# Sums, opening and attention of a graph attention layer joined into one block, first row masked during the sums, and the node GRU reordered

**Profiler page.** One profiled execution on the slowest core, in us unless ns is written; L12 is line 12 of the kernel. 1 busy time (PEld: TensorE's weight loads), 2 busy tenths in 40 slices (PEclk: granted clock), 3 DMA queues, 4 the chain that ended last, 5 costly groups with the idle time before them and its releaser, 6 DMA issues. The chain is left out here.

```text
span 2749.2 us, 56120 instructions
## 1 busy us (share of the span) xinstructions
PE 2533.4 (92%) x23341; PEld 2434.8 (89%) x23341; DVE 1609.7 (59%) x2395; ACT 1296.4 (47%) x1429; POOL 730.5 (27%) x920
## 2 busy tenths in 40 slices
PE   4889889998679999999999996679999999999999
PEld 3889879996379999999999994379999999999999
DVE  5884423334689999999999974434444442001434
ACT  4673130002668888888888872245555551000000
POOL 2552000003165656666565611420000000000000
PEclk8999979998889999999999998789999999999999
DMA  9595457676334343433434313033343346878885
GB/s 373 222 341 204 163 220 262 259 265 232 122 116 165 125 185 125 164 145 143 167 125 185 126 64 133 31 154 130 146 153 141 134 153 245 294 290 302 299 302 193
DMA packets 58384, 522.09 MB, mean 190 GB/s; under 512 B 8320, under 2 KB 18080, under 8 KB 27808
## 3 DMA queue, kind: packets, MB, share of 16 engines
q1 hardware_dynamic: 53664, 518.47, 50.7%
q10 hardware_dynamic: 4608, 2.10, 0.3%
HBM read 509.91 MB, written 10.63 MB: 189 GB/s over the span
## 5 line engine op out<-in xcount | busy, mean ns | idle before, releaser
L1215 PE MATMUL banks<-hW,region 128*128 128x128 f32 x6144 | 771.7, 279 | 0.0
L1215 PEld LDWEIGHTS banks<-hW,region 128*128 128x128 f32 x6144 | 719.2, 193 | 0.0
L1162 DVE SCALAR_TENSOR_TENSOR region<-banks,region 128x1024 f32<-128x1024 f32 x384 | 452.1, 1215 | 25.9 <-ACT banks L1254 23.5
L1254 ACT ACTIVATE banks<-banks 128x1024 f32<-128x1024 f32 x384 | 382.1, 1007 | 118.0 <-PE banks L1205 116.6
L875 POOL TENSOR_SCALAR row<-row 128x1024 f32<-128x1024 f32 x128 | 358.9, 2813 | 271.9 <-DMA row<-in_adj_dram 266.5
L843 DVE CUSTOM_DVE_ANT_0 region<-row,ebc 128x4096 f32<-128x4096 f32 x96 | 424.2, 4419 | 0.2 <-DVE row L834 0.2
L853 ACT ACTIVATE region<-region,stats 128x4096 f32<-128x4096 f32 x96 | 355.5, 3703 | 0.0
L1859 DVE TENSOR_TENSOR wgt<-expd,blk 128x1024 f32<-128x1024 f32 x128 | 156.8, 1225 | 254.8 <-ACT expd L1742 229.8
L1205 PE MATMUL banks<-mrow,prow 128*128 128x128 bf16 x3072 | 236.4, 220 | 39.9 <-DVE region L1162 29.4
L1614 PE MATMUL banks<-xw_ones,wgt 128*128 128x129 f32 x2048 | 257.2, 278 | 3.3 <-DVE wgt L1859 3.3
L1603 PE MATMUL banks<-xhT 128*128 (+1 forms) x2048 | 251.6, 276 | 0.0
(11 more groups left out here) (262 smaller groups left out, 2539.2 us busy)
## 6 DMA issues: line engine op xcount, KB each, us to landing
blk<-in_adjT_blk_dram SPq DMA_DIRECT2D x64, 2048.0 KB, 7.8
region<-in_adjT_blk_dram SPq DMA_DIRECT2D x58, 2048.0 KB, 7.8
row<-in_adj_dram SPq DMA_DIRECT2D x32, 2048.0 KB, 9.3
blk<-in_adj_cols_dram SPq DMA_DIRECT2D x32, 2048.0 KB, 7.7
ebc<-in_adjT_blk_dram SPq DMA_DIRECT2D x27, 2048.0 KB, 7.8
row<-in_adjT_blk_dram SPq DMA_DIRECT2D x7, 2048.0 KB, 10.0
hW<-in_adjT_blk_dram SPq DMA_DIRECT2D x3, 2048.0 KB, 13.7
ebc<-e_spill SPq DMA_DIRECT2D x3, 2048.0 KB, 12.5
```

Of the source, the lines that this page charges most:

```text
L1162: nc.vector.scalar_tensor_tensor(out=wgt[q % WGT][:, :], in0=ps[:, 2 * (q % BANKS):2 * (q % BANKS) + 2, :] .rearrange("p a c -> p (a c)"), ...
L1215: last = nc.tensor.matmul(ps[:, 6 + u, h * D:(h + 1) * D], wgt[q % WGT][:, k * P:(k + 1) * P], hW[:, (j * HEADS + h) * D:(j * HEADS + h + ...
L1254: nc.scalar.activation(at, at, ACT.Exp).then_inc(s_r, 1)
```

**Old kernel.**

| what | value |
|---|---|
| median of 3 runs | 2752.18 us (2748.99 to 2753.23) |
| the profiled execution | 2750.96 us, its span 2749.2 us, mean granted clock of TensorE 0.962 |
| TensorE matmul (PE) busy | 2533.4 us, 92% of the span |
| VectorE (DVE) busy | 1609.7 us, 59% |
| ScalarE (ACT) busy | 1296.4 us, 47% |
| GpSimd (POOL) busy | 730.5 us, 27% |

**Reference program.**

```python
def _L1_gnn_ref(h, node_adj, edge_adj, gat_W, gat_a, edge_..., node_...):
    def _gru_cell(x, hstate, Wih, Whh, bih, bhh):
        gi = x @ Wih.T + bih
        gh = hstate @ Whh.T + bhh
        ir, iz, inn = jnp.split(gi, 3, axis=1)
        hr, hz, hn = jnp.split(gh, 3, axis=1)
        r = sigmoid(ir + hr)
        z = sigmoid(iz + hz)
        n = jnp.tanh(inn + r * hn)
        return (1.0 - z) * n + z * hstate
    def _gat_head(h, node_adj, edge_adj, W, a):
        hW = h @ W
        hp = (node_adj > 0) @ hW
        hm = (node_adj < 0) @ hW
        e_plus = leaky_relu(jnp.concatenate([hp, hm], axis=1) @ a, ALPHA)[:, 0]
        e_minus = leaky_relu(jnp.concatenate([hm, hp], axis=1) @ a, ALPHA)[:, 0]
        att = jnp.where(edge_adj > 0, e_plus[None, :], NEG_INF)
        att = jnp.where(edge_adj < 0, e_minus[None, :], att)
        return (softmax(att, axis=1) * edge_adj) @ hW
    # node_adj_norm and edge_adj_norm are adj with a zero diagonal; dn, de the diagonals
    node_support = node_adj_norm @ h
    edge_output = _gru_cell(node_support, h, edge_Wih, ...)
    edge_support = mean of _gat_head over 3 heads
    node_output = _gru_cell(edge_support, h, node_Wih, ...)
    return de[:, None] * edge_output + dn[:, None] * node_output

x = _layernorm(x + _L0_gnn_ref(x, adj, ...))
x = _layernorm(x + _L1_gnn_ref(x, adj, adj, ...))
x = _layernorm(x + _L2_gnn_ref(x, adj, ...))   # cosine attention, W2 and a bias
x = _layernorm(x + _L3_gnn_ref(x, ..., adj, ...))
```

**Modification.** The three blocks of the second layer become one, so engines no longer meet between sums, opening and attention; waits on semaphores take the place of the meetings. The load of row 0 is issued behind the last load of the sums, and GpSimd masks it while they run; row 1 is loaded as soon as the scores are ready, ahead of the broadcast score rows. In the opening the score transposes stand within the second last product (after 20 of 32 matmuls), the first row's scores go ahead of the first candidate, three hidden groups are kept instead of two, and the GRU has two buffers for its hidden part. 1024 instead of 2048 columns of the first attention tile are loaded early. In the node GRU, TensorE takes the gates of group q first, then the output's transposes, then the unit vectors; their weighting, and GpSimd's normalising of the group, come one step later. The diff is shown without changes of indentation alone, with lines left out at "...".

```diff
-        self.tr, self.hb, self.tz, self.n = work
+        self.tr, self.tz, self.n = work[:3]
+        self.hb = work[3:]
...
         act.wait_ge(self.s_h, q + 1)
-        if q >= 1:
-            act.wait_ge(self.s_o, q)
-        nc.scalar.activation(self.hb, ps[:, 1, :], ACT.Identity, bias=self.bias[:, 3:4]).then_inc(self.s_hb, 1)
+        if q >= 2:
+            act.wait_ge(self.s_o, q - 1)
+        nc.scalar.activation(self.hb[q % 2], ps[:, 1, :], ACT.Identity, bias=self.bias[:, 3:4]).then_inc(self.s_hb, 1)
     def last_tanh(self, act, q):
         act.wait_ge(self.s_z, q + 1)
+        if q >= 1:
+            act.wait_ge(self.s_c, 3 * q)
         nc.scalar.activation(self.tz, ps[:, 2, :], ACT.Tanh, scale=0.5, bias=self.bias[:, 1:2]).then_inc(self.s_tz, 1)
...
         dve.wait_ge(self.s_i, q + 1)
-        nc.vector.scalar_tensor_tensor(out=self.n, in0=self.hb, scalar=0.5, in1=ps[:, 3, :], op0=ALU.mult,
+        if q >= 1:
+            dve.wait_ge(self.s_o, q)
+        nc.vector.scalar_tensor_tensor(out=self.n, in0=self.hb[q % 2], scalar=0.5, in1=ps[:, 3, :], op0=ALU.mult,
...
+                def first_row(signed):
+                    if signed:
+                        sp.wait_ge(s_pn, NT)
+                    sp.dma_start(row[:, 0:N], adj[0:P, :]).then_inc(s_row[0], 16)
+                either_way(sp, load, then=first_row)
+            def sums_vector(dve):
...
-            braw, bias = masked[:, HALF + 1792:HALF + 1798], masked[:, HALF + 1800:HALF + 1804]
-            work = [chunks[:, HALF + i * 512:HALF + (i + 1) * 512] for i in range(4)]
+            FIRST = 1024
+            hid = [masked[:, FIRST + 512 + i * 512:FIRST + 1024 + i * 512] for i in range(3)]
+            rest = masked[:, FIRST + 2048:]
+            wih, whh = rest[:, 0:384], rest[:, 384:768]
+            braw, bias = rest[:, 768:774], rest[:, 776:780]
+            work = [chunks[:, HALF + i * 512:HALF + (i + 1) * 512] for i in range(4)] + [masked[:, FIRST:FIRST + 512]]
             def ns_group(q):
                 return nsT[:, q * 512:(q + 1) * 512]
-            edge = Gru("edge", ns_group, lambda q: hid[q % 2], wih, whh, bias, work, ns_group)
+            edge = Gru("edge", ns_group, lambda q: hid[q % 3], wih, whh, bias, work, ns_group)
...
-                @block.sync
-                def _(sp):
+            def open_sync(sp):
+                sp.wait_ge(s_pn, NT)
                 sp.dma_start(wih, t_in["edge_WihT"]).then_inc(s_in, 16)
                 sp.dma_start(whh, t_in["edge_WhhT"]).then_inc(s_in, 16)
-                    sp.dma_start(braw, t_in["edge_b"].rearrange("a (k p) -> p (a k)", p=P), allow_slow_non_contiguous=True).then_inc(s_in, 16)
+                sp.dma_start(braw, t_in["edge_b"].rearrange("a (k p) -> p (a k)", p=P),
+                             allow_slow_non_contiguous=True).then_inc(s_in, 16)
                 def hidden(q):
-                        sp.dma_start(hid[q % 2], xT_dram[:, q * 512:(q + 1) * 512]).then_inc(s_hid[q % 2], 16)
-                    hidden(0)
-                    hidden(1)
-                    sp.dma_start(row[:, 0:N], adj[0:P, :]).then_inc(s_row[0], 16)
+                    sp.dma_start(hid[q % 3], xT_dram[:, q * 512:(q + 1) * 512]).then_inc(s_hid[q % 3], 16)
+                for q in range(3):
+                    hidden(q)
+                sp.wait_ge(s_esc, 1)
+                sp.dma_start(row[:, N:2 * N], adj[P:2 * P, :]).then_inc(s_row[1], 16)
                 sp.wait_ge(s_ec, 2)
-                    for s in range(3):
+                for s in (2, 0, 1):
                     sp.dma_start(e_dram[s * HEADS:(s + 1) * HEADS, :].rearrange("h (t p) -> (h t) p", p=P),
-                                     e_rows[0:HEADS * NT, s * P:(s + 1) * P]).then_inc(s_wr, 16)
-                    sp.wait_ge(s_wr, 48)
+                                 e_rows[0:HEADS * NT, s * P:(s + 1) * P]).then_inc(s_wr[s // 2], 16)
+                sp.wait_ge(s_wr[1], 16)
                 for h in range(HEADS):
-                        if h >= RING - TAIL:
                     sp.wait_ge(s_ns, NT - RING + h + 1)
                     sp.dma_start(ebc[:, h * N:(h + 1) * N],
                                  e_dram[2 * HEADS + h:2 * HEADS + h + 1, :]
                                  .broadcast_to([P, N])).then_inc(s_ebc[h], 16)
-                    sp.dma_start(row[:, N:2 * N], adj[P:2 * P, :]).then_inc(s_row[1], 16)
-                    sp.dma_start(blk[0][:, 0:HALF], adjT[0][:, 0:HALF]).then_inc(s_at[0], 16)
+                sp.dma_start(blk[0][:, 0:FIRST], adjT[0][:, 0:FIRST]).then_inc(s_at[0], 16)
                 for q in range(GROUPS):
                     sp.wait_ge(edge.s_o, q + 1)
                     sp.dma_start(edge_dram[:, q * 512:(q + 1) * 512], ns_group(q)).then_inc(s_dn, 16)
-                        if q + 2 < GROUPS:
-                            hidden(q + 2)
-                    sp.dma_start(blk[0][:, HALF:], adjT[0][:, HALF:]).then_inc(s_rest, 16)
+                    if q + 3 < GROUPS:
+                        hidden(q + 3)
+                sp.dma_start(blk[0][:, FIRST:], adjT[0][:, FIRST:]).then_inc(s_rest, 16)
                 sp.wait_ge(s_dn, 16 * GROUPS)
                 sp.dma_start(blk[1][:, :], adjT[1]).then_inc(s_at[1], 16)
-                @block.gpsimd
...
-                @block.tensor
-                def _(pe):
+            def open_tensor(pe):
+                BREAK = 20
                 for n in range(TAIL):
                     t = NT - TAIL + n
-                        ns_product(pe, t, t % RING, 4 + n)
                     if n == 0:
+                        ns_product(pe, t, t % RING, 4, 0, BREAK)
                         pe.wait_ge(s_esc, 1)
                         nc.tensor.transpose(ps[0:HEADS * NT, 6, 0:P], esc[:, 0:HEADS * NT], ident[:, :])
                         nc.tensor.transpose(ps[0:HEADS * NT, 6, P:2 * P], esc[:, HEADS * NT:], ident[:, :])\
                             .then_inc(s_row_e, 1)
                         pe.wait_ge(s_ends, 1)
                         nc.tensor.transpose(ps[0:2 * HEADS, 7, 0:P], ends, ident[:, :]).then_inc(s_endsT, 1)
+                        ns_product(pe, t, t % RING, 4, BREAK)
                         pe.wait_ge(s_all, 1)
                         nc.tensor.matmul(ps[:, 7, 0:2 * HEADS], every[0:2 * HEADS, :],
-                                     ident[0:2 * HEADS, 0:2 * HEADS], start=True, stop=True).then_inc(s_same, 1)
+                                         ident[0:2 * HEADS, 0:2 * HEADS], start=True, stop=True)\
+                            .then_inc(s_same, 1)
+                    else:
+                        ns_product(pe, t, t % RING, 4 + n)
                 pe.wait_ge(s_in, 48)
                 pe.wait_ge(s_nsr, NT)
                 for q in range(GROUPS):
-                        pe.wait_ge(s_hid[q % 2], 16 * (q // 2 + 1))
+                    pe.wait_ge(s_hid[q % 3], 16 * (q // 3 + 1))
                     edge.gates(pe, q)
                     if q == 0:
                         pe.wait_ge(s_e, HEADS)
...
                                     ps[:, 4 + k, :].bitcast(BF16)[:, n * P:(n + 1) * P],
                                     pcol[:, t * P:(t + 1) * P], identb[:, :])
                             last.then_inc(s_pt, 1)
+                    if q == 5:
                         pe.wait_ge(s_init, 1)
                         pe.wait_ge(s_prow, 4)
                         turn_max(pe, 0, 0)
...
+                    if q < len(EARLY):
+                        t, h = EARLY[q]
+                        row_sum(act, t, t, h)
+                    if q == 5:
+                        max_row(act, 0, 0)
                     if q == 0:
-                            act.wait_ge(s_wr, 48)
+                        act.wait_ge(s_wr[0], 32)
+                        act.wait_ge(s_wr[1], 16)
                         for k in range(4):
                             act.wait_ge(s_pt, k + 1)
                             nc.scalar.copy(prow[:, k * CH:(k + 1) * CH],
                                            ps[:, 4 + k, :].bitcast(BF16)[:, 0:CH]).then_inc(s_prow, 1)
-                        if 2 <= q < 2 + len(EARLY):
-                            t, h = EARLY[q - 2]
-                            row_sum(act, t, t, h)
-                    max_row(act, 0, 0)
...
-                        dve.wait_ge(s_hid[q % 2], 16 * (q // 2 + 1))
-                        edge.candidate(dve, q)
-                        if 1 <= q <= len(EARLY):
-                            t, h = EARLY[q - 1]
+                def early(n):
+                    t, h = EARLY[n]
                     if h == 0:
                         row_diagonal(dve, t, t)
                     if t == 0:
...
                             dve.wait_ge(s_ns, NT)
                     row_ready(dve, t, h)
                     row_scores(t, t, h)
+                early(0)
+                for q in range(GROUPS):
+                    edge.candidate(dve, q)
+                    if q + 1 < len(EARLY):
```

(215 more changed lines are left out.)

538 lines of the change are left out of this document (231 added, 307 removed).

**Effect.** The kernel now needs 1.6% less time.

The changed kernel takes 2706.28 us, median of four runs (2704.87 to 2707.20), against 2751.20 us; the ratio is 0.9836, 95% interval 0.9819 to 0.9853. The profiled execution took 2706.54 us, with a span of 2704.7 us.

| stretch | before, us | after, us | difference |
|---|---|---|---|
| start to the end of the edge GRU | 741.26 | 728.54 | -12.7 |
| from there to the diagonal of row 2 | 27.44 | 28.88 | +1.4 |
| from there to the first gates of the node GRU | 922.71 | 924.70 | +2.0 |
| first gates to the first weighted sum of the cosine layer | 131.74 | 96.48 | -35.3 |
| the rest | 926.05 | 926.10 | 0.0 |

The account below looks back on a forecast made before the run. The prediction took chains of small steps across engines to bound the kernel where the change acts, TensorE elsewhere. 2752 less 33 (node GRU) less 15 (opening) gave 2704 us, within 2686 to 2726.

Parts of the forecast that it names:

- Node steps: Node GRU, steps three to seven: VectorE's 6.71 us idle per step nearly vanishes, leaving 9.35; 33 us less in all.
- perhaps 3 us behind step seven: Node GRU, end after step seven: GpSimd's roots come ahead of its normalising, perhaps 3 us gained.
- The opening: Opening, up to the edge GRU's end: that end, at 741.26 us before, comes 17 us earlier.
- 3.6 us for the meeting of the engines: Opening, before the second last product: joining the blocks removes a meeting of 3.58 us, counted as 3.6.
- 7 for an earlier first candidate: Opening: the first candidate, at 671.46 before, starts earlier as scores and product no longer wait for each other; about 7 us.
- 6 for shorter steps: Opening, edge GRU: gates and hidden loads ahead bring its end about 6 us earlier.
- the next gate: Row 2's mask, 27.4 us after the edge GRU's end: unchanged but for 1.5 us back, so 15 us gained.
- The way to slower: Attention tiles in the joined block: worse phase of row masks and scores, 2 us in each of 30, 60 us, hence 2764.

**Why the prediction was right, and where a step missed.**

**The main cause.** In the node GRU stage TensorE transposed the unit vectors (the normalised rows for the cosine layer) of an earlier group before it took the next group's gates. These unit vectors are VectorE's last work in a step, so the gates, ScalarE's tanh and VectorE's next candidate (the `n` of the GRU) stood in line behind it, and VectorE idled 31.5 us over five steps. With the gates first the same five steps take 46.7 us instead of 78.2. With that one order put back the kernel took 2730.42 us against 2706.28: 24 us. With the whole node stage put back it took 2737.50 us: 31 us of the 45 come from the node stage. The traces before and after say 35.3 us for the stage, and 33.4 for the stage put back; executions of one kernel lie 2 to 9 us apart, so a few us between these figures say nothing.

**Node steps: 33 us forecast, about 35 in the traces; that the step length agrees is luck.** The forecast took the idle time of one step, 6.71 us, times five, which left a step of 9.35 us, "about VectorE's own work", and it added perhaps 3 us behind step seven. The five idle times were 31.5 us, not 33.6. The steps measured 7.68, 8.49, 10.19, 10.19 and 10.19 us, 9.35 on average, but not for the reason given. VectorE's own work is 7.55 us a step: with three quarters of the normalising left out on GpSimd the steps fell to that, and the kernel to 2694.26 us. The 9.35 us still held two smaller waits for TensorE, 1.8 us a step (5.8 and 3.0 us over five), which went as well; and GpSimd, whose roots and normalising fill each late step almost without a gap, put 1.8 back (8.9 us over five, 2.64 in each of the last three). The forecast had named GpSimd as almost as loaded as VectorE; it was the more loaded one, 10.19 us against 7.55. Behind step seven, from its unit vectors to the first weighted sum of the cosine layer, 28.0 us became 25.5.

**The opening: 17 us forecast for the end of the edge GRU, 12.7 measured. This is the step that failed.** It was put together from 3.6 us for the meeting of the engines, 7 for an earlier first candidate and 6 for shorter steps.

- The 3.6 us for the meeting were wrong. With three blocks and two meetings again the kernel took 2704.21 us, no more than the joined one. TensorE idled at that place 3.58 us with a meeting and 5.08 us without: in the joined kernel the time goes to its own load of the flag that tells signed weights and the jump over the code skipped for them, for with the skipped variant placed first it was zero. VectorE did start on the scores 4.3 us earlier without the meeting (638.33 against 642.63), but nothing that counts waited for it. A wait that ends at a block's end need not be a wait for the other engines.
- The 7 us for an earlier start were wrong too: the first candidate moved from 671.46 to 668.72. ScalarE's first tanh started 5.1 us earlier (665.00 against 670.07), but the first score row now stands ahead of the candidate, and the rows that it reads left for memory no earlier. TensorE transposed the scores 2.9 us earlier (649.38 against 652.29), in the middle of a product; ScalarE, however, still copies that whole product first, and took the scores at 652.75 against 652.71, so that the store of the score rows went out at 653.32 against 653.28. VectorE, done with its level comparisons, waited 2.58 us for the broadcast rows to be loaded back. With TensorE's idle time gone (the skipped variant first) the store went out 3.9 us earlier and the first candidate came 3.0 us earlier, at 665.71. No run moved ScalarE's copy alone, so what that would give is not shown.
- The steps gained more than the 6 us: 10.0 us from first candidate to end (69.8 to 59.8). One score row of 4.42 us lies ahead of them now; the second buffer of the hidden part is worth 3.2 us of it by the trace of the kernel in which only that was undone (2712.16 us); the remainder, some 2.4 us, was not tested.

**What the next gate takes.** The attention goes on when GpSimd has masked row 2 of the adjacency. The forecast held the distance from the edge GRU's end to that mask at 27.4 us, with 1.5 us more for the longer load ahead of it. It went from 27.44 to 28.88 us. So 15 us were expected past this gate and 11.3 came.

**The way to slower** that the forecast named was a worse phase of row masks and scores in the 32 attention tiles. From row 2's diagonal to the last matmul of the attention the two traces show 902.0 and 904.1 us, and kernels with the same attention code between 901.1 and 904.5. The forecast's 60 us did not occur, and as 902.0 lies inside the range of the changed code, the 2 us need not belong to the change.

The misses, 2 us more gain in the node stage and 4 to 6 us less in the opening and attention, partly cancel, so the forecast of 2704 us lies closer to 2706.28 than its terms do, and that too is luck.

**What to carry to other kernels.**

In a software-pipelined loop across engines, issue first on each in-order engine what starts the next step's chain, and put work of older groups, whose inputs come at the end of the previous step, behind it. Follow a result that is to come earlier through every engine that hands it on: in the opening TensorE's part moved and ScalarE's did not. Look before the change for the engine that will bind next: here GpSimd, busy in the background, became the limit once the idle time was gone. Before counting a block's end as removable, see what each engine does there by itself; here a flag load and a jump stayed when the meeting went.

**What the runs showed of the hardware.**

GpSimd's small operations are held up by VectorE. In the late node steps after the change most of them take 0.20 us, but 0.63 to 0.67 us beside VectorE's operations that read two tensors from SBUF; GpSimd and then VectorE, timeline after:

```profile
1737.14 0.23 POOL L1724 TENSOR_SCALAR node_roots<-moments 128x4 f32<-128x4 f32 x1
1737.46 0.67 POOL L1725 TENSOR_SCALAR node_roots<-node_roots 128x8 int32<-128x8 int32 x1
1738.21 0.65 POOL L1728 TENSOR_TENSOR node_roots<-node_roots 128x8 f32<-128x8 f32 x1
1738.94 0.65 POOL L1729 TENSOR_TENSOR node_roots<-node_roots 128x8 f32<-128x8 f32 x1
1739.67 0.63 POOL L1730 TENSOR_SCALAR node_roots<-node_roots 128x8 f32<-128x8 f32 x1
1740.39 0.20 POOL L1732 TENSOR_TENSOR node_roots<-node_roots 128x8 f32<-128x8 f32 x1
...
1743.40 3.43 POOL L1711 TENSOR_SCALAR x<-x,moments,node_roots 128x128 f32<-128x128 f32 x4
```

```profile
1737.41 0.66 DVE L559 TENSOR_TENSOR node_work<-blk,node_work 128x512 f32<-128x512 f32 x1
1738.11 0.69 DVE L562 SCALAR_TENSOR_TENSOR node_work<-node_work 128x512 f32<-128x512 f32 x1
1738.83 0.69 DVE L565 SCALAR_TENSOR_TENSOR node_outT<-node_work 128x512 f32<-128x512 f32 x1
1739.56 0.69 DVE L1822 TENSOR_TENSOR node_outT<-node_outT,blk 128x512 f32<-128x512 f32 x1
```

Each held-up operation lasts about as long as the VectorE operation beside it, and they come one by one. After the last step, with VectorE idle most of the time, the same roots and normalising take 8.15 us a group (normalising at 1753.58 to the next at 1761.73) instead of 10.19; the four operations above account for 1.8 us of the difference (2.60 us in all, 0.80 at 0.20 each) and the normalising for 0.24 (3.43 against 3.19). The Trainium skill, "SBUF — State Buffer", section "Who interferes with whom", says that a VectorE instruction with two SBUF inputs contends with a GpSimd instruction that reads SBUF. These rows agree: 0.65 us against 0.20.

TensorE's granted clock rose with its idle time gone: in the stretches of steps three to seven, before and after (us, busy time of PE, PEld, DVE, ACT, POOL, then the clock, DMA share, GB/s):

```profile
1718.00:1796.00 78.00, 48.60 (x155) 27.50 (x156) 36.97 (x111) 23.00 (x49) 35.06 (x105) 0.78 0.09 30
```

```profile
1707.00:1754.00 47.00, 33.71 (x142) 20.12 (x140) 37.11 (x112) 20.11 (x44) 39.93 (x99) 0.95 0.20 68
```

The clock is 0.95 after and 0.78 before, where the first gates behind each idle time took 1.9 us a pair (1.02 us later in the step). In the step at 1765 us, where TensorE had just idled 5.89 us, the clock was at the lower of its two levels during these gates:

```profile
1766.40:1769.70 3.30, 3.30 (x5) 1.30 (x5) 0.00 (x0) 0.00 (x0) 2.96 (x7) 0.50 0.03 10
```

The two pairs of gates that ScalarE's first tanh waits for took 3.4 us there and take 1.7 us at the full clock, so by an estimate from these rows 1.7 of the 6.71 us that VectorE idled in that step were the clock's. TensorE's busy time fell from 48.6 us for 155 recorded matmuls to 33.7 us for 142.

In front of the second last product of the sums TensorE idled 3.4 to 5.2 us in the kernels that have the flag's load and the jump over skipped code there, and not at all where the skipped variant stands ahead of the sums; the first mask sums then start at 396.64 us, against 393.88 to 395.17 in the others. The Trainium skill, "Runtime: NRT & Kernel Launch", section "Instruction fetch mechanics", says that a taken branch whose target lies outside the fetched pages forces a fetch before execution goes on. The traces agree with a stall at the jump; how much of it is the fetch and how much the flag's load they do not show.
